# Output stage of a top-k token layer: GpSimd makes the kept values of the first two tiles, ScalarE makes the guesses' coefficients

**Profiler page.** How to read it: one execution, slowest core, us unless ns; L and a number is a source line. 1 busy time by engine, 2 the same in 40 slices (tenths; PEclk the granted TensorE clock), 3 DMA queues, 4 the chain that set the end, 5 groups by cost and what they waited for, 6 DMA issues and landing times.

```text
span 83.5 us, 1520 instructions
## 1 busy us (share of the span) xinstructions
PE 64.9 (78%) x354; PEld 49.4 (59%) x354; DVE 68.4 (82%) x415; ACT 48.9 (59%) x145; POOL 30.4 (36%) x111
## 2 busy tenths in 40 slices
PE   3989997959968999663974949559999999982910
PEld 3978892639357448552662829445446599971900
DVE  0199998979993989969998997789999999999410
ACT  6440386776491179989167575999668976211300
POOL 6951258886400455584027833520013141000000
PEclk9999999999999999999999999999999999999996
DMA  1999980000000000000000000000000000000120
GB/s 22 329 328 369 406 196 8 0 0 0 0 0 8 0 4 4 0 0 0 0 0 0 0 0 0 0 4 0 0 0 8 0 0 0 0 4 0 63 77 2
DMA packets 2251, 3.82 MB, mean 46 GB/s; under 512 B 256, under 2 KB 896, under 8 KB 2240
## 3 DMA queue, kind: packets, MB, share of 16 engines
q1 hardware_dynamic: 2240, 3.71, 13.4%
HBM read 3.44 MB, written 0.26 MB: 44 GB/s over the span
## 4 chain that ended last, share of the span: by engine, by line
DVE 41%; ACT 18%; PE 14%; POOL 11%; issue 8%; DMA 3%; DVEq 0%; POOLq 0%
ACT sign_out L592 8%; DVE cand L900 5%; PE ps_q L1293 5%; DVE below L887 4%; PE ps_c L1241 4%; DVE junk L732 3%; DMA par<-ssm 3%; DVE cand_left L913 3%; DVE ranked L908 3%; DVE r L939 3%; POOL rstd L395 2%; ACT rt L597 2%; DVE pick_a L921 2%; POOL ranked L469 2%; DVE p L998 2%
## 5 line engine op out<-in xcount | busy, mean ns | idle before, releaser
L1190 PE MATMUL ps_h<-warm 128*128 128x128 f32 x132 | 19.3, 302 | 2.1 <-POOL warm L366 1.3
L1190 PEld LDWEIGHTS ps_h<-warm 128*128 128x128 f32 x132 | 17.8, 213 | 4.7 <-issue 2.3
L900 DVE MAX8 cand<-below 128x8 f32<-128x73 f32 (+3 forms) x79 | 15.2, 215 | 0.0
L1293 PE MATMUL ps_q<-piwt,rt 128*128 128x256 f32 x32 | 8.0, 392 | 4.5 <-ACT rt L597 4.5
L1241 PE MATMUL ps_c<-xn_t,tap_diag 128*128 128x256 f32 (+13 forms) x40 | 8.7, 364 | 0.8 <-ACT tap_diag L517 0.8
L1293 PEld LDWEIGHTS ps_q<-piwt,rt 128*128 128x128 f32 x32 | 5.7, 189 | 6.1 <-ACT rt L597 5.5
L1241 PEld LDWEIGHTS ps_c<-xn_t,tap_diag 128*128 128x128 f32 x40 | 6.5, 189 | 2.7 <-ACT tap_diag L517 2.1
L887 DVE SCALAR_TENSOR_TENSOR below<-g,ranked 128x512 f32<-128x512 f32 x8 | 6.0, 746 | 0.9 <-POOL ranked L453 0.7
L430 POOL TENSOR_SCALAR coef<-rates,gsum 128x5 f32<-128x5 f32 x6 | 2.8, 471 | 9.0 <-ACT g L622 8.8
L939 DVE SCALAR_TENSOR_TENSOR r<-g,thr 128x512 f32<-128x512 f32 (+1 forms) x9 | 6.1, 685 | 0.0
L592 ACT ACTIVATE sign_out<-g,coef 128x512 f32<-128x512 f32 x6 | 4.3, 716 | 1.1 <-POOL coef L430 1.1
(11 more groups left out here) (179 smaller groups left out, 161.5 us busy)
## 6 DMA issues: line engine op xcount, KB each, us to landing
xt<-x_t SPq DMA_DIRECT2D x6, 256.0 KB, 5.1
piwt<-piw_t SPq DMA_DIRECT2D x1, 512.0 KB, 7.2
wt<-w_t SPq DMA_DIRECT2D x1, 384.0 KB, 3.3
ipt<-ip_t SPq DMA_DIRECT2D x1, 256.0 KB, 5.8
ops<-op SPq DMA_DIRECT2D x1, 256.0 KB, 6.9
par<-ssm SPq DMA_DIRECT2D x1, 225.5 KB, 2.6
oiwt<-oiw_t SPq DMA_DIRECT2D x1, 128.0 KB, 7.0
out<-o_sb SPq DMA_DIRECT2D x1, 128.0 KB, 1.7
```

The costliest lines, as they stand in the source:

```text
L900: chain[s, t] = step(V.max(out=cands[s][:, t, 8 * q:8 * q + 8], in_=src))
L1190: last = T.matmul(ps_h[:, 0:P], warm[:, 0:P], warm[:, 0:P], start=True, stop=True)
L1293: last = T.matmul(ps_q[t % 2][:, 0:N_PROC], rt[:, t % 2, c * P:(c + 1) * P], piwt[:, c, :], start=(c == 0), stop=(c == N_IN // P - 1))
```

**Timings so far.**

- time, median of 3 runs: 85.4 us (85.25 to 87.16)
- the profiled execution's own time: 85.28 us
- its span in the profile: 83.5 us
- granted TensorE clock: 0.992
- DVE (VectorE) busy: 68.4 us, 82%
- ACT (ScalarE) busy: 48.9 us, 59%
- POOL (GpSimd) busy: 30.4 us, 36%
- PE (TensorE) busy: 64.9 us, 78%, with matmuls that only keep it warm

**Reference program.**

```python
input_acts = gelu(einsum('bsd,nd->bsn', x, input_patterns))            # 512 wide
top_in_acts, top_in_idx = top_k(input_acts, 64)                        # stage 0
input_repr = zeros(...).at[bi, si, top_in_idx].set(top_in_acts)
process_acts = gelu(einsum('bsn,pn->bsp', input_repr, process_input_weights))
top_p_acts, top_p_idx = top_k(process_acts, 128)                       # stage 1
p_weights = softmax(top_p_acts)
agg_value = einsum('bsk,bskd->bsd', p_weights, process_values[top_p_idx])
output_acts = gelu(einsum('bsd,od->bso', agg_value, output_input_weights))   # 512 wide
top_o_acts, top_o_idx = top_k(output_acts, 64)                         # stage 2
out = einsum('bsk,bskm->bsm', top_o_acts, output_patterns[top_o_idx])
```

**Patch.** In stage 2, tiles 0 and 1, `keep` leaves VectorE. GpSimd makes the same values with two instructions (`keep_out`): a mask g >= thr, then mask * g; it starts on them when `pick` has signalled `thr` on a new semaphore. The tiles 2 and 3 of stage 2 are kept on VectorE as before, and TensorE waits for them on a semaphore of their own. The coefficients of the first guesses (tiles 1 to 3 of stages 0 and 2, 5 numbers for a token) go from GpSimd to ScalarE, which makes each right after the tile's Gelu.

```diff
# GpSimd
-            coefficients(0, 1)
             first_correction(0, 1)
             second_start(0, 1)
-            coefficients(0, 2)
             second_correction(0, 1)
-            coefficients(0, 3)
...
-            for t in range(1, TILES):
-                coefficients(2, t)
-                first_correction(2, t)
+            def keep_out(t):
+
+                j = 2 * TILES + t
+                pool.wait_ge(s_thr, t + 1)
+                G.tensor_scalar(mask[:, t % 2, :], g3[:, t, :], thr[:, j:j + 1], None, ALU.is_ge).then_inc(s_mask, 1)
+                pool.wait_ge(s_mask, t + 1)
+                G.tensor_tensor(r1[:, t, :], mask[:, t % 2, :], g3[:, t, :], ALU.mult).then_inc(fast.picked_out, 1)
+
+            first_correction(2, 1)
+            first_correction(2, 2)
+            keep_out(0)
+            first_correction(2, 3)
+            keep_out(1)
# ScalarE
+            READY = (s_g1, None, fast.a_out)
+
+            def coefficients(s, t):
+
+                j = s * TILES + t
+                act.wait_ge(s_order, 23)
+                act.wait_ge(READY[s], t + 1)
+                A.activation(coef[:, j, :], rates[:, SUM_ROW[s], :], ACT.Copy,
+                             scale=gsum[:, j:j + 1]).then_inc(s_coef[s], 1)
...
             gelu_in(0)
             gelu_in(1)
+            coefficients(0, 1)
             count(0, 0, 1)
             gelu_in(2)
+            coefficients(0, 2)
             count(0, 1, 1)
             gelu_in(3)
+            coefficients(0, 3)
             count(0, 2, 1)
...
             gelu_out(fast, 1)
+            coefficients(2, 1)
             move_agg(fast, 2)
             count(2, 0, 1)
             move_weights(fast, 3)
             gelu_out(fast, 2)
+            coefficients(2, 2)
             move_agg(fast, 3)
             count(2, 0, 2)
             count(2, 1, 1)
             gelu_out(fast, 3)
+            coefficients(2, 3)
# VectorE
-                chain[s, t] = step(at_rank(s, t, pick_a[:, t, 0:RANKS[s][t]], 0, thr[:, j:j + 1]))
+                picked = at_rank(s, t, pick_a[:, t, 0:RANKS[s][t]], 0, thr[:, j:j + 1])
+                if s == 2 and t < 2:
+                    picked.then_inc(s_thr, 1)
+                else:
+                    chain[s, t] = step(picked)
...
-            KEPT = (fast.picked_in, None, fast.picked_out)
+            KEPT = (fast.picked_in, None, s_last_kept)
...
-                keep(s, t)
+                if s == 0 or t == 2:
+                    keep(s, t)
...
+                if s == 2:
+                    dve.wait_ge(s_thr, 2)
# TensorE
-            outputs_t(fast, 2)
-            pe.wait_ge(fast.picked_out, TILES)
+            pe.wait_ge(s_last_kept, 1)
+            pe.wait_ge(fast.out_t, 1)
+            transposes(r1, 2, range(N_OUT // P), fast.picked_out_t)
+            pe.wait_ge(s_last_kept, 2)
             pe.wait_ge(fast.out_t, TILES - 2)
             last_outputs_t(0)
-            pe.wait_ge(fast.picked_out, TILES + 1)
+            pe.wait_ge(s_last_kept, 3)
             last_outputs_t(1)
```

More of the change, by code:

```diff
@@ L216, in build @@
         redo = sb("redo", [1, 1], mybir.dt.int32)
+        mask = sb("mask", [P, 2, N_OUT])
         left = sb("left", [P, N_IN])
@@ L281, in build @@
         s_count = [[sem(f"s_count{s}{n}") for n in range(3)] for s in range(3)]
+        s_thr = sem("s_thr")
+        s_mask = sem("s_mask")
+        s_last_kept = sem("s_last_kept")
         s_bad = sem("s_bad")
@@ L422, in norm2_std @@
                                 ALU.pow).then_inc(s_rstd, len(tiles))
[L424 to L431, removed]
             def first_correction(s, t):
```

**Predicted.** VectorE was taken to bound the output stage and ScalarE stage 0. From 85.4 us, minus 1.3 (keeps), plus 0.8 (given back to GpSimd), plus 0.2 (stage 0) gave 85.1 us, range 84.2 to 86.1.

**Effect.** The edit cost 1.9% of the run time.

The change makes the kernel slower: the median of its four executions is 87.61 us (86.33 to 87.98), that of the kernel before, run beside it, 86.28 us (85.25 to 88.11). The ratio is 1.0187, 95% interval 1.0108 to 1.0266. In some executions of either kernel TensorE's clock is lowered for a while, and one such execution of the changed kernel (87.56 us, granted clock 0.97) is in that ratio; where the granted clock was 0.988 or more, the changed kernel took 85.96, 86.13 and 86.33 us and the kernel before 84.93 to 85.50 us.

What follows compares the result with a forecast made beforehand.

Steps and rivals of the forecast that it cites:

- The two keeps come off VectorE's path, 1.3 us: Output stage: the chain of waits passes through both removed keeps, 0.65 us each; 1.3 us less if nothing else moved.
- Stage 0 loses 0.2 us: Stage 0, ScalarE: first coefficient saves about 0.2 us, two others add about 0.25 each; guesses of tiles 2, 3 0.2 later.
- GpSimd and VectorE exclude each other, also the other way round; 0.8 us is given back: Output stage: GpSimd's mask makes VectorE's two-input below start some 0.4 us late, twice; 0.8 of the 1.3 us lost.
- The mask takes 0.65 us: Output stage, GpSimd: 512-wide mask estimated at about 0.65 us, from a 256-wide one-input instruction of 0.41 us.
- The product ends just before the next pick: Output stage, GpSimd: product of about 1.0 us waits for below, runs beside one-input maxima unhindered, ends before the next pick.
- the rival named for a slower kernel: Output stage: product outlasts the maxima, delaying next pick and tile 3's correction 0.5 us each; 86.1 us, no own chance given.
- TensorE and ScalarE have slack for the later kept values: Output stage: TensorE and ScalarE can take kept values that come 2 us later.

**Why the prediction was wrong.**

The prediction was 85.1 us (84.2 to 86.1), a little faster than 85.4; the changed kernel took 1.9% longer than the kernel before (interval 1.1 to 2.7%). With TensorE's clock up nearly throughout, at 0.988 or more, the two profiled executions are 0.85 us or 1.0% apart; the rest of the 1.9% is one execution with a lowered clock. The main cause of the loss is stage 0 (from its first Gelu to the first move of its kept values), 0.61 us: ScalarE, the bound there, was given three small instructions. The output stage, which was to gain 0.5 us, gave the 1.31 us of its two keeps back entirely and 0.19 us more. So of the distance between the forecast and the 0.85 us, 0.41 us lie in stage 0 and 0.69 us in the output stage, where 0.38 us are a wait that nobody had foreseen and 0.31 us the effects of a mask taken for too short.

- **The two keeps come off VectorE's path, 1.3 us.** Right. With GpSimd's mask replaced by a write of a constant (the kept values of two tiles then unmasked), the output stage took 14.17 us against 15.10 before, the whole gain less one wait of 0.38 us.
- **Stage 0 loses 0.2 us.** This step failed, in its size. The prediction put 0.25 us on each of the second and third coefficients, let the first win 0.2, and then let only 0.2 us of the rest reach the guesses. A coefficient costs 0.40 us: the instruction takes 0.30 us and starts only 0.28 us after the start of the read of the Gelu's sum, which it needs and which the count behind it had followed after 0.09 us. The first won 0.12, and the sum of 0.68 us arrived almost whole, as 0.61 us, at the first move of stage 0. With only the coefficients moved, stage 0 took 10.23 us, with the coefficients of stage 0 put back 9.59, against 9.60 before. Almost nothing absorbed the added instructions: VectorE's wait for the guess of tile 2 grew from 0.69 to 1.06 us, and one of 0.38 us for that of tile 1 came anew. The Trainium skill, "ScalarE: Activation LUTs", section "What ACT_TABLE_LOAD costs", gives 186 ns plus 93 ns for a pointer operand plus 0.83 ns an element; for 5 elements that is an estimate of 0.28 us, and the trace agrees with 0.30 us. The wait ahead of the instruction, and how little of the cost was absorbed, are the larger part of the mistake.
- **GpSimd and VectorE exclude each other, also the other way round; 0.8 us is given back.** The mechanism was right, and the 0.8 us of the two `below` (VectorE's two-input instruction that zeroes all above the guess) too: they took 0.39 and 0.43 us longer beside the mask, together 0.82 us. That the size came out is in part luck, as the mask it was worked out from took more than twice as long as assumed (next step). Where the `below` started first (only the keeps moved), it kept its 0.73 us and the mask went from 1.58 to 2.00. The reading behind the step was loose in one point: the coefficient of 0.87 us in the kernel before ended 0.18 us after the keep beside it, not with it.
- **The mask takes 0.65 us.** Wrong by more than a factor of two: 1.58 us, also with nothing but one-input maxima beside it. The estimate was scaled from a GpSimd instruction of 256 elements in 0.41 us that does another operation. The longer mask did no more harm in the `below`: by the spans that was held up only until 0.5 us into the mask (started 0.10 us after it, stretched by 0.39; in the second tile 0.07 and 0.43). But it made the chain mask, product, correction long.
- **The product ends just before the next pick.** Missed. It took 1.27 us (1.0 was put on it), could start only when the long mask had ended, and ended 0.3 us after the start of the pick (the small two-input instruction that reads the threshold), which waited: picks of 0.35 and 0.33 us instead of 0.24. The correction of tile 3 in GpSimd's queue held the next `below` by 0.11 us more. That was the rival named for a slower kernel, at a fraction of its price (0.31 us in place of 1.0). With the coefficients left on GpSimd it was worth more: VectorE then waited 1.21 us for that correction, and the kernel took 1.0079 times as long as before (interval 1.0041 to 1.0118).
- **Not foreseen: 0.38 us ahead of the last pick.** VectorE waits 0.48 us there instead of 0.10 in every kernel whose VectorE program is two instructions shorter (five traces), and not in the three others: the kernel before, the one with the keeps put back, and the one with two idle one-column memsets at the start of the program. By these traces the instruction's place in the program decides. An 8 KB load of instructions starts 1.3 to 1.4 us before that pick where there is no wait and 0.66 to 0.67 us after it where there is one; none is under way during the wait. What makes VectorE wait isn't shown and stays open.
- **TensorE and ScalarE have slack for the later kept values.** Right: from the last keep to the last result 3.80 us in both kernels, and no new wait of VectorE for TensorE.

The sums: stage 0 +0.61, keeps -1.31, `below` +0.82, picks +0.20, correction +0.11, the wait that goes with the place in the program +0.38: +0.81 us, of 0.85 measured. With the coefficients of stage 0 back on GpSimd and VectorE's instructions at their old places, the change was level: 85.36 us against 85.38 us (means at a clock of 0.988 or more), ratio 0.9951 (0.9889 to 1.0012).

On the collision the Trainium skill, "SBUF — State Buffer", section "SBUF: two separate sides", says that a VectorE instruction with two SBUF inputs and a GpSimd instruction that reads SBUF take a shared pair of ports as an exclusive lock, whoever starts first for the whole instruction. The product agrees: a pick of 0.24 us that started 0.06 us into a product took 1.24 us and ended 0.04 us after it. The memset, which reads nothing, agrees as well: the `below` beside it took 0.74 us. By that rule the mask would have held the `below` nearly to the mask's end, 1.5 us each; the traces have 0.39 and 0.43 us. The measurement decides: for this instruction the hold ended after 0.5 us, at least by the spans of the profile, which are rough on GpSimd.

**What to carry to other kernels.**

Before an instruction goes to another engine, ask what that engine bounds in each stage where it arrives, not only where the relief is wanted: here the move of the coefficients to ScalarE was free in the output stage (worth 0.68 us beside the new work on GpSimd) and cost 0.61 us in stage 0. Price GpSimd's instructions by the same operation at the same width. Check every two-input VectorE instruction that may start while GpSimd reads, even one of 24 elements (0.24 us became 1.24), and every small GpSimd instruction that VectorE needs and that queues behind a long one (1.21 us of waiting). And price a small instruction with the wait for its input: the coefficient of 5 elements took 0.30 us and added 0.40 us.

**What the runs showed of the hardware.**

- A GpSimd comparison of a tile of 128 x 512 float32 against a column took 1.58 us, a product of two such tiles 1.27 us, a memset of one 0.53 us; VectorE did comparison and product in one instruction of 0.73 us. The Trainium skill, "GPSIMD Engine Reference", section "3.1 Elementwise — side-by-side cycle accounting", puts a two-input operation at 2.6 cycles an element, at 1.2 GHz an estimate of 1.11 us for 512; the 1.27 us agree with it but for 0.16 us. The same section has 0.77 us as its best case for 512 elements; the comparison took twice that.
- One-input maxima and match-replaces of VectorE ran beside comparison and product at their usual 0.20 to 0.23 us, and a two-input instruction (`below`) ran beside a memset at 0.74 us; beside the comparison it took 1.12 and 1.16 us. Writes and single reads did not collide, two-input reads did.
- Two idle instructions at the start of VectorE's program took away 0.38 us of waiting at one place some 450 instructions later.
